# The last two steps' tokens are run through every expert and masked, instead of being sorted

**Profiler page.** How to read it: one execution, slowest core, us unless ns; L and a number is a source line. 1 busy time by engine, 2 the same in 40 slices (tenths; PEclk the granted TensorE clock), 3 DMA queues, 4 the chain that set the end, 5 groups by cost and what they waited for, 6 DMA issues and landing times.

```text
span 239.7 us, 5829 instructions
## 1 busy us (share of the span) xinstructions
PE 215.5 (90%) x1748; PEld 201.7 (84%) x1748; DVE 167.7 (70%) x721; ACT 107.1 (45%) x396; POOL 139.1 (58%) x168
## 2 busy tenths in 40 slices
PE   7899999999998999999999999999996989699700
PEld 3688889788998999999999999999986878599700
DVE  1557787885886688668867876788789876389700
ACT  2577778655544535353535463534351122133200
POOL 8000544615757375757675757575757777667750
PEclk9999999999999999999999999999997699799975
DMA  6999998869979988999899989648966469995210
GB/s 198 419 376 384 392 369 269 274 208 286 358 268 320 362 257 321 296 400 285 288 283 401 292 283 320 271 182 262 365 211 248 180 212 353 356 316 181 78 53 0
DMA packets 31669, 66.98 MB, mean 279 GB/s; under 512 B 4241, under 2 KB 13077, under 8 KB 31510
## 3 DMA queue, kind: packets, MB, share of 16 engines
q1 hardware_dynamic: 22692, 40.52, 52.4%
q0 software_dynamic: 8528, 25.70, 27.9%
q10 hardware_dynamic: 420, 0.40, 0.5%
HBM read 38.75 MB, written 28.77 MB: 282 GB/s over the span
## 4 chain that ended last, share of the span: by engine, by line
PE 72%; DMA 7%; POOL 6%; issue 5%; DVE 3%; SPq 2%; ACT 1%; ACTq 1%; DVEq 0%; POOLq 0%
PE acc L740 44%; PE py L740 14%; PE hTp L787 7%; PE tTp L827 4%; POOL out L403 4%; DMA ring<-sorted_rows 3%; POOL sorted_rows L393 3%; DMA bias<-b 2%; PE prk L740 2%; DMA sorted_rows<-rows,slot 1%; SPq L315 1%; DMA out<-tile_out,tile_id 1%; PE hTp L827 1%; DVE hl L553 1%; SPq L290 1%
## 5 line engine op out<-in xcount | busy, mean ns | idle before, releaser
L393 POOL DMA_INDIRECT sorted_rows<-rows,slot x64 | 63.3, 990 | 61.9 <-DVE slot L607 47.0
L403 POOL DMA_INDIRECT out<-tile_out,ring x55 | 54.5, 991 | 25.1 <-DVE tile_out L689 15.4
L450 ACT ACTIVATE rows<-acc 128x256 f32<-128x256 f32 x64 | 24.6, 384 | 48.0 <-PE acc L740 48.0
L553 DVE TENSOR_TENSOR hl<-hTp,hh 128x128 fp32r<-128x128 f32 x128 | 31.0, 284 | 16.8 <-ACT hh L459 16.2
L459 ACT CAST hh<-hTp 128x128 fp32r<-128x128 f32 x128 | 27.8, 269 | 31.4 <-PE hTp L787 31.4
L689 DVE SCALAR_TENSOR_TENSOR tile_out<-py,ring 128x256 f32<-128x256 f32 x52 | 25.1, 484 | 23.8 <-PE py L740 23.6
L740 PE MATMUL acc<-wx_lo,x_hi 128*128 128x256 f32 x124 | 40.0, 322 | 0.0
L740 PE MATMUL acc<-whr_hi,hh 128*128 128x264 f32 (+1 forms) x128 | 36.9, 308 | 0.0
L740 PE MATMUL acc<-whr_lo,hh 128*128 128x264 f32 (+1 forms) x128 | 33.9, 285 | 0.0
L740 PE MATMUL acc<-wx_hi,x_hi 128*128 128x256 f32 x124 | 31.9, 280 | 0.0
L740 PE MATMUL acc<-whr_hi,hl 128*128 128x264 f32 (+1 forms) x128 | 26.7, 290 | 2.0 <-issue 1.6
(11 more groups left out here) (126 smaller groups left out, 508.2 us busy)
## 6 DMA issues: line engine op xcount, KB each, us to landing
ring<-sorted_rows SPq DMA_DIRECT2D x71, 264.0 KB, 5.0
rows<-x SPq DMA_DIRECT2D x16, 512.0 KB, 8.9
xg<-xT SPq DMA_DIRECT2D x15, 512.0 KB, 5.6
sorted_rows<-filler SPq DMA_DIRECT2D x8, 264.0 KB, 9.2
ring<-weT SPq DMA_DIRECT2D x1, 2048.0 KB, 11.9
sorted_rows<-rows,slot POOLq DMA_INDIRECT x64, 5.5
out<-tile_out,ring POOLq DMA_INDIRECT x55, 5.1
xg<-xT SPq DMA_DIRECT2D x1, 384.0 KB
```

The lines of the kernel that those rows point to most:

```text
L393: pool.indirect_dma_start(out=srt[:, :], out_offset=bass.IndirectOffsetOnAxis(ap=slot[:, t:t + 1], axis=0), in_=rows[v][:, s, :], in_offse ...
L403: pool.indirect_dma_start(out=out_rows, out_offset=bass.IndirectOffsetOnAxis(ap=index, axis=0), in_=tile_out[q % RO][:, :], in_offset=None ...
L450: nc.scalar.activation(rows[v][:, s, 0:D], acc[t % NA][:, 0:D], ACT.Tanh).then_inc(h_ready, 1)
L553: V.tensor_tensor(hl[:, k, :], hTp[k][:, 0:P], hh[:, k, :].bitcast(F32), ALU.subtract).then_inc(lo_ready, 1)
```

**Starting point.**

- time, median of 3 runs: 238.72 us (238.48 to 239.91)
- profiled execution, its own time: 241.62 us
- span of the profile: 239.7 us
- mean granted TensorE clock: 0.961
- TensorE matmul busy: 215.5 us (90%) x1748
- VectorE busy: 167.7 us (70%) x721
- ScalarE busy: 107.1 us (45%) x396
- GpSimd busy: 139.1 us (58%) x168
- scatters of sorted rows / of results: 64 / 55 recorded, 990 ns each
- chain that ended last: PE 72%, DMA 7%, POOL 6%, issue 5%, DVE 3%

**Task.**

```python
def _L0_cond_ref(x, h0, Wx, Wh, b):
    xW = jnp.einsum('ntd,dh->nth', x, Wx) + b
    def step(prev_h, xw_t):
        next_h = jnp.tanh(prev_h @ Wh + xw_t)
        return (next_h, next_h)
    _, hs = jax.lax.scan(step, h0, jnp.swapaxes(xW, 0, 1))
    return jnp.swapaxes(hs, 0, 1)

def _L0_ffn_ref(x, router_w, router_b, expert_w, expert_b):
    logits = jnp.einsum('bsd,ed->bse', x, router_w) + router_b
    probs = jax.nn.softmax(logits, axis=-1)
    weights = jnp.max(probs, axis=-1)
    top1 = jnp.argmax(probs, axis=-1)
    y_all = jnp.einsum('bsd,eod->bseo', x, expert_w) + expert_b
    y = jnp.take_along_axis(y_all, top1[:, :, None, None], axis=2)[:, :, 0, :]
    return y * weights[:, :, None]

x = x + _L0_ffn_ref(_L0_cond_ref(x, cond_1024, Wx, Wh, b), ...)
```

**Change tried.** The tokens of steps 62 and 63 (`OWN = 2`) no longer get a slot, are not scattered to DRAM and not read back. Their turned high and low parts are kept in SBUF (`own_hi`, `own_lo`). From step 66 to step 89, sixteen times (2 steps x 8 experts), TensorE applies one expert's matrix to all 128 tokens of a step, into the bank `acc` that the recurrence has left, and VectorE copies the rows of the tokens that chose this expert into `own_y` with `copy_predicated`. After the eighth expert VectorE scales and adds x, and ScalarE's queue stores the step's result. The table of step 64 is gone, that of step 62 is the last one and speaks of 20 tiles; the number of tiles falls from 71 to 69 and the last step of the loop from 94 to 92. The table's last parts are made one step later (`PART_D` 63 to 64, `COPY` 64 to 65), with the extra operations that only the last table has.

```diff
-NT = NTOK // P + E - 1
+OWN = 2
+TS = T - OWN
+NT = TS + E - 1
...
-ENDS = (4, 8, 12, 16, 20, 24, 28, 32, 36, 40, 44, 48, 52, 56, 60, 62, 64)
-TABLES = (12, 20, 28, 36, 44, 52, 56, 62, 64)
+ENDS = (4, 8, 12, 16, 20, 24, 28, 32, 36, 40, 44, 48, 52, 56, 60, 62)
+TABLES = (12, 20, 28, 36, 44, 52, 56, 62)
...
-PART_D = {12: 16, 62: 63, 64: 66}
-COPY = {12: 17, 62: 64, 64: 67}
-COUNT_ON = {12: 18, 52: 56, 62: 64}
+PART_D = {12: 16, 62: 64}
+COPY = {12: 17, 62: 65}
+COUNT_ON = {12: 18, 52: 56}
...
+NOWN = OWN * E
+OWN_AT = {T + 2 + i * (LAST - 3 - T) // NOWN: i for i in range(NOWN)}
...
+        def parts_of_h(t):
+            return (hh, hl) if t < TS else (own_hi[t - TS], own_lo[t - TS])
+        own_bank = acc[T % NA][:, 0:D]
...
+            for m in range(OWN):
+                act.wait_ge(own_ready, m + 1)
+                act.dma_start(out[:, TS + m, :], own_out[:, m, :]).then_inc(own_stored, 16)
+            act.wait_ge(own_stored, 16 * OWN)
...
+            def choose_own():
+                n = slice(TS, T)
...
+                dve.wait_ge(lg_ready, T)
+                step(V.reduce_max(top[:, n], logit[:, n, :], AX.X))
+                V.tensor_tensor(below[:, n, :], logit[:, n, :], over_e(top), ALU.subtract).then_inc(d_ready, 1)
+                dve.wait_ge(d_ready, len(ENDS) + 1)
+                step(V.scalar_tensor_tensor(out=at_top[:, n, :], in0=below[:, n, :], scalar=0.0,
+                                            in1=e_less[:, 0:OWN, :], op0=ALU.is_ge, op1=ALU.mult))
+                step(V.tensor_reduce(choice[:, n], at_top[:, n, :], AX.X, ALU.min))
+                V.tensor_tensor(own_oh[:, :, :], e_less[:, 0:OWN, :], over_e(choice), ALU.is_equal).then_inc(own_oh_ready, 1)
+            def weigh_own():
+                dve.wait_ge(e_ready, len(ENDS) + 1)
+                step(V.reduce_sum(ex_sum[:, TS:T], ex[:, TS:T, :], AX.X))
+                V.reciprocal(own_w[:, :], ex_sum[:, TS:T]).then_inc(own_w_ready, 1)
+            def take_own(i):
+                m, e = divmod(i, E)
+                if i == 0:
+                    dve.wait_ge(own_oh_ready, 1)
+                else:
+                    dve.wait_ge(own_taken, i)
+                dve.wait_ge(own_made, i + 1)
+                V.copy_predicated(own_y[:, m, :], own_oh[:, m, e:e + 1].bitcast(U32).to_broadcast([P, D]),
+                                  own_bank).then_inc(own_taken, 1)
+                if e == E - 1:
...
+                    V.scalar_tensor_tensor(out=own_out[:, m, :], in0=own_y[:, m, :], scalar=own_w[:, m:m + 1],
+                                           in1=rows[v][:, s, COL_X:COL_X + D], op0=ALU.mult,
+                                           op1=ALU.add).then_inc(own_ready, 1)
...
+                if t == T:
+                    choose_own()
+                if t == T + 1:
+                    weigh_own()
...
                 if q is not None:
                     finish(q)
+                if t in OWN_AT:
+                    take_own(OWN_AT[t])
...
+            def apply_own(i):
+                m, e = divmod(i, E)
+                cols = slice(e * D, (e + 1) * D)
+                if i == 0:
+                    pe.wait_ge(lg_ready, T)
+                else:
+                    pe.wait_ge(own_taken, i)
+                mm(own_bank, two_ones[:, :], be_parts[:, cols], start=True)
+                for k in range(KC):
+                    mm(own_bank, own_hi[m][:, k, :], we_hi[k][:, cols])
+                    mm(own_bank, own_hi[m][:, k, :], we_lo[k][:, cols])
+                for k in range(KC):
+                    last = mm(own_bank, own_lo[m][:, k, :], we_hi[k][:, cols], stop=(k == KC - 1))
+                last.then_inc(own_made, 1)
...
                 if t in RANK:
                     rank(RANK[t])
+                if t in OWN_AT:
+                    apply_own(OWN_AT[t])
```

More of the change, by code:

```diff
@@ L53 @@
 PLACE = {n + (2 if n < SLOW else 1): r for r, n in enumerate(ENDS)}
-PART_A = {12: 14, 62: 63, 64: 65}
-PART_B = {12: 15, 62: 63, 64: 65}
-PART_C = {12: 15, 62: 63, 64: 66}
-PART_D = {12: 16, 62: 63, 64: 66}
-COPY = {12: 17, 62: 64, 64: 67}
-COUNT_ON = {12: 18, 52: 56, 62: 64}
+PART_A = {12: 14, 62: 63}
+PART_B = {12: 15, 62: 63}
+PART_C = {12: 15, 62: 63}
+PART_D = {12: 16, 62: 64}
+COPY = {12: 17, 62: 65}
+COUNT_ON = {12: 18, 52: 56}
 for _n in TABLES:
@@ L145, in rnn_moe_kernel @@
         hl = sb("hl", [P, KC, P], F32R)
+        own_hi = [sb(f"own_hi{m}", [P, KC, P], F32R) for m in range(OWN)]
+        own_lo = [sb(f"own_lo{m}", [P, KC, P], F32R) for m in range(OWN)]
+        own_oh = sb("own_oh", [P, OWN, E])
+        own_w = sb("own_w", [P, OWN])
+        own_y = sb("own_y", [P, OWN, D])
+        own_out = sb("own_out", [P, OWN, D])
         logit = sb("logit", [P, T, E])
@@ L265, in rnn_moe_kernel @@
         t_out = [sem(f"t_out{i}") for i in range(RO)]
+        own_oh_ready = sem("own_oh_ready")
+        own_w_ready = sem("own_w_ready")
+        own_made = sem("own_made")
+        own_taken = sem("own_taken")
+        own_ready = sem("own_ready")
+        own_stored = sem("own_stored")
         def unit(t):
@@ L346, in _ @@
                         while landed < TABLES[j]:
-                            sp.wait_ge(scat[landed // GS % NU], (landed // GS // NU + 1) * (16 * GS))
+                            rows_in = min(GS, TS - landed)
+                            sp.wait_ge(scat[landed // GS % NU], landed // GS // NU * (16 * GS) + 16 * rows_in)
                             landed += GS
@@ L382, in _ @@
             pool.memset(done_plus[:, :], (3 * P - 1) / (2.0 * P))
+            pool.memset(own_y[:, :, :], 0.0)
             pool.memset(be_parts[:, :].bitcast(F32), 0.0).then_inc(consts, 1)
@@ L458, in h_high @@
                     act.wait_ge(tr_ready, KC * t + k + 1)
-                    nc.scalar.copy(hh[:, k, :], hTp[k][:, 0:P]).then_inc(hi_ready, 1)
+                    nc.scalar.copy(parts_of_h(t)[0][:, k, :], hTp[k][:, 0:P]).then_inc(hi_ready, 1)
             def experts_high(n):
@@ L513, in _ @@
                 if t == T:
-                    exps(CHOOSE[T])
+                    act.wait_ge(d_ready, len(ENDS) + 1)
+                    nc.scalar.activation(ex[:, TS:T, :], below[:, TS:T, :], ACT.Exp).then_inc(e_ready, 1)
+            for m in range(OWN):
+                act.wait_ge(own_ready, m + 1)
+                act.dma_start(out[:, TS + m, :], own_out[:, m, :]).then_inc(own_stored, 16)
+            act.wait_ge(own_stored, 16 * OWN)
         @block.vector
@@ L552, in h_low @@
                     dve.wait_ge(hi_ready, KC * t + k + 1)
-                    V.tensor_tensor(hl[:, k, :], hTp[k][:, 0:P], hh[:, k, :].bitcast(F32), ALU.subtract).then_inc(lo_ready, 1)
+                    hi, lo = parts_of_h(t)
+                    V.tensor_tensor(lo[:, k, :], hTp[k][:, 0:P], hi[:, k, :].bitcast(F32), ALU.subtract).then_inc(lo_ready, 1)
             def experts_low(n):
@@ L692, in finish, with over_e @@
                                        op0=ALU.mult, op1=ALU.add).then_inc(t_o, 1)
+            def choose_own():
+                n = slice(TS, T)
+                def over_e(a):
+                    return a[:, n].rearrange("p (s o) -> p s o", o=1).to_broadcast([P, OWN, E])
+                dve.wait_ge(lg_ready, T)
[20 more added lines that the diff above has]
+                if e == E - 1:
+                    v, use, s = unit(TS + m)
+                    dve.wait_ge(own_w_ready, 1)
+                    dve.wait_ge(xn_in[v], (use + 1) * 16)
+                    dve.wait_ge(own_taken, i + 1)
+                    V.scalar_tensor_tensor(out=own_out[:, m, :], in0=own_y[:, m, :], scalar=own_w[:, m:m + 1],
+                                           in1=rows[v][:, s, COL_X:COL_X + D], op0=ALU.mult,
+                                           op1=ALU.add).then_inc(own_ready, 1)
             part_a, part_b, part_c, part_d = by_step(PART_A), by_step(PART_B), by_step(PART_C), by_step(PART_D)
@@ L727, in _ @@
                     table_d(part_d[t])
-                if t == COPY[T] + 2:
+                if t == T:
+                    choose_own()
+                if t == T + 1:
+                    weigh_own()
+                if t == COPY[TS] + 2:
                     table_skips()
@@ L772, in recur_high @@
                     pe.wait_ge(hi_ready, KC * (t - 1) + k + 1)
-                    mm(a, hh[:, k, :], whr_hi[:, k, n])
-                    mm(a, hh[:, k, :], whr_lo[:, k, n])
+                    mm(a, parts_of_h(t - 1)[0][:, k, :], whr_hi[:, k, n])
+                    mm(a, parts_of_h(t - 1)[0][:, k, :], whr_lo[:, k, n])
             def recur_low(t):
@@ L779, in recur_low @@
                     pe.wait_ge(lo_ready, KC * (t - 1) + k + 1)
-                    last = mm(acc[t % NA][:, n], hl[:, k, :], whr_hi[:, k, n], stop=(k == KC - 1))
+                    last = mm(acc[t % NA][:, n], parts_of_h(t - 1)[1][:, k, :], whr_hi[:, k, n], stop=(k == KC - 1))
                 last.then_inc(pre_ready, 1)
@@ L887, in _ @@
```

(2 more changed lines are left out.)

**Forecast.** TensorE was to replace GpSimd as the tail's bound: 226.5 + 11 - 5.5 = 232 us, last scatter 1.5 us later at 233.5 instead of about 232.3 us, about +1 us; 239.6 us predicted, range 235.6 to 243.2 us.

**After the run.** New time over old: 1.0213, so slower.

The changed kernel took 244.49 us (median of 4 runs, 243.16 to 245.89) beside 239.22 us for the kernel before on the same chip: ratio 1.0213, 95% interval 1.0167 to 1.0259. In a second measurement it took 244.18 us beside 239.49 us, ratio 1.0193 (1.0149 to 1.0238). The change makes the kernel about 4.7 to 5.3 us slower; the forecast was 239.6 us with 235.6 to 243.2 us.

What follows compares the result with a forecast made beforehand.

Steps and rivals of the forecast that it cites:

- That GpSimd sets the end before and TensorE after: Tail from 212 us: GpSimd at 1.29 us per scatter bounds the kernel before; TensorE at 1.6 us per step bounds the changed one.
- The size of the added work: Behind step 66: sixteen products of about 0.82 us, together 13 us of TensorE, and sixteen masked copies of about 0.5 us.
- That step 66 would start 3 us sooner: Steps 64 to 66: with some 4 us of small VectorE operations removed, step 66 starts perhaps 3 us sooner.
- That the gap at 205 us gives back some 2.5 us: From 205 to 210 us, TensorE's gap before the last table's first tiles is filled, part of 5.5 us recovered.
- GpSimd's trail behind the last tile: Kernel's end: GpSimd finishes some 5 us after TensorE before the change; the last scatter is out 1.5 us after TensorE with it.
- The way in which the kernel might have become faster: From 180 us on: nearly all slack filled, clock stays up, TensorE ends at 228.5 us, kernel takes 235.5 us; faster by over 1% 0.22.
- The rival that the delayed table costs: Follow-up's rival: putting the last table off by a step held step 66 back; undoing it saves 1.5 us or more; no chance given.

**Why the prediction was wrong.**

**The main cause.** The sixteen added products are 112 matmuls, 13.3 us of TensorE at 0.83 us each, in a tail that TensorE then bounds. That is more than the idle time of TensorE there (3.2 us in the more typical of two profiles of the kernel before) and the time by which GpSimd finished behind it could hide. With 96 of them taken away and all else of the change kept, the kernel took 237.47 us, less than the 239.95 us of the kernel before beside it (ratio 0.9906); with the products alone put into the kernel before it took 246.0 us (ratio 1.0253). The change itself measured 1.0213 and 1.0193, some 5 us slower, where about +1 us was forecast.

**That GpSimd sets the end before and TensorE after: right.** Before, the last scatter ended 5.2 and 6.8 us after the last tile was finished, in its two profiles, paced by 1.29 us per scatter; after, 2.3 us in both, and GpSimd waits for tiles. The four scatters saved (5.2 us of GpSimd) are therefore not a gain in the changed kernel. The forecast put the last scatter's end 1.5 us behind TensorE's; it came 2.8 us behind the start of the last tile's scaling, which is where TensorE is done. The last three tiles have no product between them and come faster (0.7 to 0.8 us apart) than GpSimd takes them.

**The size of the added work: right.** 13 us forecast, 13.3 us measured; a masked copy 0.45 us where 0.5 us was forecast.

**That step 66 would start 3 us sooner: wrong, and this is the step that failed.** The forecast took some 4 us of small VectorE operations as removed between steps 64 and 66 and let TensorE come 3 us sooner. From the tanh of step 61 to the tile of step 66 the kernel before took 18.1 us in both of its profiles, the changed kernel 18.0 and 17.8 us: 0.1 to 0.3 us gained. VectorE did get its relief (3.05 us busy from 185 to 190 us instead of 4.37 us, and 10.4 instead of 13.1 us from 180 to 195 us), but TensorE waited 1.73 us for it in step 64, and right behind this wait its granted clock fell: it was 0.53 on average, that is mostly 1.2 GHz, from 185 to 190 us and 0.79 from 190 to 195 us. The kernel before had stood at 0.50 from 185 to 190 us too; the relief did not take this away. Its matmuls started 0.21 instead of 0.115 us apart, and VectorE waited for TensorE (0.98 and 1.33 us) instead of the reverse. With sixteen meaningless matmuls put into TensorE's wait of step 64, the clock stayed at 1.00, the step-66 tile came 16.2 us after that tanh, 1.6 to 1.8 us sooner, and the kernel took 242.31 us, ratio 1.0112 instead of 1.0193 to 1.0213. So more than half of the missing 2.7 to 2.9 us came back in the one run in which the clock was held; the rest is not separated by a run, and the unchanged kernel was not run with its own wait filled.

The Trainium skill's page "TensorE: Matmul & The Clock Gate", section "What's actually happening", says that the gate passes half or all of the clock's pulses by how busy TensorE has recently been, and that activity is what releases it. By that rule, filling a wait with work can pay for itself; the runs agree, with 0.53 from 185 to 190 us unfilled and 1.00 filled.

**That the gap at 205 us gives back some 2.5 us: wrong against the profile it was read from, near the truth for a typical execution.** In the first profile of the kernel before the tiles at 205 us came 4.1 us later than at 1.04 us each (13 matmuls from 205 to 210 us, clock 0.72); in a second profile of the same kernel 0.9 us later (38 matmuls at 1.00). A further gap near 197 us, which the forecast did not name, held 1.8 and 2.3 us. In all, from the tile of step 66 to the last one the two profiles took 35.4 and 32.3 us, where 28 steps of 1.04 us make 29.1 us: idle time of 6.3 and 3.2 us, of which the changed kernel leaves 0.3 us. So 6.0 us were filled against the first profile and 2.9 us against the second. Against the first profile this error and that on step 66 cancel: TensorE's last tile came 58.6 us after the tanh of step 61 instead of 53.5 us, 5.2 us later where 5.5 us were forecast, and that agreement is luck. Against the second profile (50.5 us) it came some 8 us later. The first profiled execution took 241.62 us, 1.2% above the median of 238.72 us; that was visible in the table of the kernel before and was not used. The second took 239.75 us.

**The sum again, with what was measured.** From the tanh of step 61 to the end of the last scatter, the changed kernel's two profiles against the second profile of the kernel before:

| term | forecast | measured |
|---|---|---|
| TensorE's work behind step 66: 26 steps and 16 products against 28 steps (27.0 + 13.3 - 29.1) | +11 us | +11.2 us |
| step 66 sooner | -3 us | -0.1 to -0.3 us |
| idle time filled behind step 66 | -2.5 us | -2.9 us |
| GpSimd's trail behind the last tile (forecast from TensorE's end, 5.8 to 1.5 us; measured from the last finished tile, 6.8 to 2.3 us) | -4.3 us | -4.5 us |
| sum | +1.2 us | +3.5 to +3.7 us |

The traces show the same sum: 61.3 and 61.5 against 57.8 us. Three terms hold within 0.4 us, and the miss of this sum is step 66.

The measured medians differ by more, 4.7 and 5.3 us; the lower ends of the intervals, 1.0167 and 1.0149, allow 4.0 and 3.6 us. The spans of the two second profiles, 242.7 and 238.0 us, differ by 4.7 us, and there the rest can be placed: 3.5 us in this stretch, 1.1 us ahead of the tanh of step 61 and 0.1 us behind the last scatter. Why the steps ahead came later stays open. That tanh came at 172.8 and 173.1 us before and at 173.9 and 174.5 us with the change, but at 173.5 us in the kernel before with the products alone, and at 172.3 and 173.2 us in two other kernels built on the changed one.

**The way in which the kernel might have become faster.** The forecast gave TensorE's end at 228.5 us and the time as 235.5 us for it, a time just outside the range of 235.6 to 243.2 us. By the same steps as the main sum, the last scatter would end at 230.0 us instead of 232.3 us, 2.3 us sooner, which makes 236.4 us. It did not come about: the clock did not stay up, and TensorE's last tile was at 232 to 233 us.

**The rival that the delayed table costs: refuted.** With the last table made one step sooner the changed kernel took 245.6 us, 0.6% more than the changed kernel as it stands in the same measurement (244.18 us).

**What to carry to other kernels.**

Work moved from a queue that paces a tail to the engine with spare time there is hidden only as far as the spare time and the queue's trail reach: here 13.3 us were put where 3 to 6 us of idle time and 5 to 7 us of trail stood, and that sum is to be made with the idle time of a typical execution, not of one profiled execution that is 1% above the median. And relief on the engine that another one waits for can be worth almost nothing when the waiting engine comes back at half its clock, as here, where it brought 0.1 to 0.3 us; look first at who waits, how long, and at the granted clock just behind the wait.

**What was not expected of the hardware.**

Two executions of the same kernel differ in one place far more than in their total: in the stretch of 205 to 210 us 13 matmuls at a mean clock of 0.72 against 38 at 1.00. The first had a wait of 1.09 us for a DMA there, the second none for a DMA and one of 0.57 us for VectorE.

With 16 matmuls of 256 columns added to a wait of TensorE the changed kernel took 1.011 of the kernel before, without them 1.019 and 1.021. With the filling, a later wait of 1.31 us was passed at full clock; without it the clock fell right behind the wait of 1.73 us.

A masked copy of 128x256 fp32 values from PSUM took 447 to 455 ns in the changed kernel, a little less than the 484 ns of a scalar_tensor_tensor of the same size with one operand in PSUM. In the changed kernel every one of the sixteen came behind a wait of VectorE for TensorE's matmuls.
